# Depthwise convolution on sixteen 32x32 TensorE tiles, two row tiles of the FFN quantised by row out of PSUM, three scalings on GpSimd

## The diff under test

- The diagonals are 32x32. A call takes four blocks, gives each a PSUM bank of its own, and issues for each tap and block four matmuls, so that sixteen 32x32 tiles of the array are addressed in turn; block f has its four groups of 32 channels turned by f mod 4. The weights of the up projection are written turned in the same way (seven rounding instructions instead of six), and the taps are loaded in four turns (four more small loads, ahead of the load of w_down). The last token window is two calls of four blocks instead of four of two.
- Tiles 2 and 3: after the row maximum, ScalarE scales and rounds the transposed rows out of PSUM, TensorE transposes the rounded rows back, and ScalarE or VectorE takes off the rounding constant from PSUM and writes the bf16 operand of the down projection. Their spreading of scales, and the scaling and rounding by VectorE in SBUF, go.
- Tile 1 gets its maximum out of transposed rows too.
- Three of the four scalings of tiles 0 and 1 are done by GpSimd instead of VectorE.
- The orders of calls and the PSUM banks on all engines are set anew, those of attention and context too.

```diff
     RING = 5
     HALVES = ((0, 1, 2, 3), (4, 5, 6, 7))
     WINDOW = ((0, P - 1), (P - 1, 2 * P - 1), (2 * P - 1, 3 * P - 1), (3 * P - 1, L))
 
-    CALLS = (((0, 1, 2, 3), (4, 5, 6, 7)), ((0, 1, 2, 3), (4, 5, 6, 7)), ((0, 1, 2, 3), (4, 5, 6, 7)), ((0, 1), (2, 3), (4, 5), (6, 7)))
+    CALLS = (((0, 1, 2, 3), (4, 5, 6, 7)), ((0, 1, 2, 3), (4, 5, 6, 7)), ((0, 1, 2, 3), (4, 5, 6, 7)), ((0, 1, 2, 3), (4, 5, 6, 7)))
     UP_PARTS = (2, 2, 2, 2)
 
-    ROW_MAX_TILES = (2, 3)
-
-    TAPPED = ()
-    SWAPPED = (1, 3, 5) if TAPPED else (1, 3, 5, 7)
-    UP_STEPS, DOWN_STEPS = 8 + (7 not in SWAPPED), 3
+    ROW_MAX_TILES = (1, 2, 3)
+
+    ROW_QUANT_TILES = (2, 3)
+
+    POOL_SCALED = ((0, 0), (0, 1), (1, 1))
+    UP_STEPS, DOWN_STEPS = 9, 3
 
     with ExitStack() as stack:
...
@@ -267,8 +277,10 @@
             sp.dma_start(ctxT[:, :, :], ctx_cols.rearrange("(k p) t -> p k t", p=P)).then_inc(ctx_loaded, 16)
             sp.dma_start(ctxR[:, :, :], rows(ctx_rows, 0, NC)).then_inc(ctx_loaded, 16)
             sp.dma_start(cw[:, :, :], conv_w).then_inc(conv_loaded, 16)
-            sp.dma_start(cw_swapped[0:Q, :, :], conv_w[Q:P]).then_inc(conv_loaded, 16)
-            sp.dma_start(cw_swapped[Q:P, :, :], conv_w[0:Q]).then_inc(conv_loaded, 16)
+            for turn in range(1, RT):
+                up = turn * ROWS
+                sp.dma_start(cw_turned[up:P, turn - 1, :, :], conv_w[0:P - up]).then_inc(conv_loaded, 16)
+                sp.dma_start(cw_turned[0:up, turn - 1, :, :], conv_w[P - up:P]).then_inc(conv_loaded, 16)
             sp.dma_start(cb[:, :], conv_b).then_inc(conv_loaded, 16)
             sp.dma_start(w_raw[:, KD * F:2 * KD * F].rearrange("p (f n) -> p f n", f=NF),
...
@@ -304,6 +316,13 @@
                 pool.wait_ge(wqk_loaded[k], 16)
                 pool.tensor_copy(by_head(k, s), by_dim(k, s)).then_inc((wq_ready, wk_ready)[s], 1)
 
+            def scale_hidden(t, h):
+                a, e = t * P, (t + 1) * P
+                pool.wait_ge(s2B_ready, spread(t))
+                pool.tensor_tensor(act_out[:, 4 * h:4 * h + 4, a:e], act_out[:, 4 * h:4 * h + 4, a:e],
+                                   s2B[:, a:e].unsqueeze(1).to_broadcast([P, 4, P]),
+                                   ALU.mult).then_inc(pool_scaled, 1)
+
             def mask(t, h):
...
@@ -311,17 +330,15 @@
                 pool.affine_select(out=own, in_=own, compare_op=ALU.is_ge, fill=0.0, base=0,
                                    pattern=[[0, 2 * KD * PAIR], [1, P]], channel_multiplier=-1).then_inc(masked, 1)
 
-            def build_ident64():
-                pool.tensor_tensor(ident64[:, :], ident[:, 0:Q], ident[:, Q:P], ALU.add).then_inc(eye64_ready, 1)
-
             def tap_diagonals(f):
 
                 if f == 0:
-                    pool.wait_ge(conv_loaded, 64)
-                    pool.wait_ge(eye64_ready, 1)
-                taps = cw_swapped if f in SWAPPED else cw
-                pool.tensor_tensor(diags[:, f, :, :], ident64[:, :].unsqueeze(1).to_broadcast([P, 3, Q]),
-                                   taps[:, f, :].unsqueeze(2).to_broadcast([P, 3, Q]),
+                    pool.wait_ge(conv_loaded, 128)
+                    pool.wait_ge(eye32_ready, 1)
+                turn = f % RT
+                taps = cw_turned[:, turn - 1, f, :] if turn else cw[:, f, :]
+                pool.tensor_tensor(diags[:, f, :, :], ident32[:, :].unsqueeze(1).to_broadcast([P, 3, ROWS]),
+                                   taps.unsqueeze(2).to_broadcast([P, 3, ROWS]),
                                    ALU.mult).then_inc(diag_ready, 1)
...
+            var_eps(2, 1)
             row_floor_square(1)
+            rstd(2, 1)
             row_floor(1)
-            var_eps(2, 1)
-            rstd(2, 1)
             var_eps(1, 3)
             rstd(1, 3)
             row_floor_square(2)
+            row_floor(2)
             var_eps(2, 2)
-            row_floor(2)
             rstd(2, 2)
             row_floor_square(3)
             row_floor(3)
             var_eps(2, 3)
             rstd(2, 3)
+            scale_hidden(0, 0)
+            scale_hidden(0, 1)
+            scale_hidden(1, 1)
 
         @block.scalar
...
@@ -506,8 +525,21 @@
                                          ACT.Silu, bias=cb[:, f:f + 1])
                 ins.then_inc(silu_ready, 1)
 
+            def row_quantise(t, h, bank):
+
+                act.wait_ge(row_factor_ready, by_row(t))
+                act.activation(act_out[:, 4 * h:4 * h + 4, t * P:(t + 1) * P],
+                               psum[:, bank, :].rearrange("p (f t) -> p f t", f=4), ACT.Identity,
+                               scale=row_factor[:, t:t + 1], bias=magic[:, 0:1]).then_inc(rows_quantised, 1)
+
+            def rows_back(t, h, bank):
+                act.wait_ge(rows_in_psum, 2 * by_row(t) - 1 + h)
+                act.activation(hq[:, 4 * h:4 * h + 4, t * P:(t + 1) * P],
+                               psum[:, bank, :].rearrange("p (f t) -> p f t", f=4), ACT.Identity,
+                               bias=minus_magic[:, 0:1]).then_inc(row_half_ready[h], 1)
+
             def s2B_copy(t, bank):
-                act.wait_ge(s2_in_psum, t + 1)
+                act.wait_ge(s2_in_psum, spread(t))
...
             token_undo(0)
-            s2B_copy(0, 4)
-            silu(3, 0, 0, 7)
-            silu(3, 0, 1, 5)
-            silu(3, 1, 0, 6)
-            s2B_copy(1, 0)
+            silu(3, 0, 0, 4)
+            silu(3, 0, 1, 7)
+            silu(3, 0, 2, 6)
+            silu(3, 0, 3, 0)
+            silu(3, 1, 0, 5)
+            silu(3, 1, 1, 2)
+            silu(3, 1, 2, 3)
+            s2B_copy(1, 7)
+            silu(3, 1, 3, 4)
             token_undo(1)
-            silu(3, 1, 1, 4)
-            silu(3, 2, 0, 5)
-            silu(3, 2, 1, 7)
-            silu(3, 3, 0, 0)
-            silu(3, 3, 1, 1)
             token_undo(2)
+            row_quantise(2, 0, 6)
+            row_quantise(2, 1, 4)
             token_undo(3)
-            s2B_copy(2, 4)
-            s2B_copy(3, 6)
+            row_quantise(3, 0, 7)
+            row_quantise(3, 1, 2)
+            rows_back(2, 1, 4)
+            rows_back(3, 1, 7)
...
+
+            def build_ident32():
+                dve.wait_ge(consts_ready, 3)
+                dve.tensor_reduce(ident32[:, :], ident[:, :].rearrange("p (r c) -> p c r", c=ROWS), AX.X,
+                                  ALU.add).then_inc(eye32_ready, 1)
...
@@ -693,22 +746,16 @@
 
             def floor_up():
 
-                src = w_part.rearrange("p (k f h c) -> p k f h c", k=KD, h=2, c=Q)
-                dst = w_up_q[:, :, :].rearrange("p k (f h c) -> p k f h c", h=2, c=Q)
-                last = SWAPPED[-1] + 1
+                src = w_part.rearrange("p (g r c) -> p g r c", r=RT, c=P)
+                dst = w_up_q[:, :, :].rearrange("p k n -> p (k n)").rearrange("p (g r c) -> p g r c", r=RT, c=P)
                 dve.wait_ge(quantise_up, 2)
-                for k in range(KD):
-                    dve.tensor_scalar(dst[:, k, 0:NF:2, :, :].rearrange("p f h c -> p f (h c)"),
-                                      src[:, k, 0:NF:2, :, :].rearrange("p f h c -> p f (h c)"),
+                for turn in range(RT):
+                    up = turn * ROWS
+                    dve.tensor_scalar(dst[:, :, turn, up:P], src[:, :, turn, 0:P - up],
                                       -1.0, None, ALU.max).then_inc(quantise_up, 1)
-                for h in range(2):
-                    for k in range(KD):
-                        dve.tensor_scalar(dst[:, k, 1:last:2, 1 - h, :], src[:, k, 1:last:2, h, :],
+                    if up:
+                        dve.tensor_scalar(dst[:, :, turn, 0:up], src[:, :, turn, P - up:P],
                                           -1.0, None, ALU.max).then_inc(quantise_up, 1)
-                if last < NF:
-                    dve.tensor_scalar(dst[:, :, NF - 1, :, :].rearrange("p k h c -> p k (h c)"),
-                                      src[:, :, NF - 1, :, :].rearrange("p k h c -> p k (h c)"),
-                                      -1.0, None, ALU.max).then_inc(quantise_up, 1)
 
             def floor_down():
...
@@ -805,16 +850,30 @@
                 dve.wait_ge(token_max_clipped, t + 1)
                 dve.reciprocal(sc4[:, t:t + 1], mq4[:, t:t + 1]).then_inc(token_scale_ready, 1)
 
+            def row_quant_factor(t):
+                dve.wait_ge(token_scale_ready, t + 1)
+                dve.tensor_scalar(row_factor[:, t:t + 1], sc4[:, t:t + 1], 127.0, None,
+                                  ALU.mult).then_inc(row_factor_ready, 1)
+
+            def rows_back(t, h, bank):
+                dve.wait_ge(rows_in_psum, 2 * by_row(t) - 1 + h)
+                dve.tensor_scalar(hq[:, 4 * h:4 * h + 4, t * P:(t + 1) * P],
+                                  psum[:, bank, :].rearrange("p (f t) -> p f t", f=4), -MAGIC, None,
+                                  ALU.add).then_inc(row_half_ready[h], 1)
+
             def scale_hidden(t, h):
```

(231 more changed lines are left out.)

262 lines of the change are left out of this document (100 added, 162 removed).

## The computation

```python
def act_quant(x):                       # per token
    scale = 127.0 / clip(max(abs(x), axis=-1, keepdims=True), 1e-05)
    return clip(round(x * scale), -128, 127) / scale

def ffn(x):                             # x: 512 x 256 on each core, after layernorm
    h = act_quant(x) @ weight_quant(w1).T            # 512 x 1024
    h = depthwise_conv1d(h, conv_w, conv_b)          # 3 taps along the tokens, each channel by itself
    h = silu(h)
    return act_quant(h) @ weight_quant(w2).T         # 512 x 256

x = x + attention(layernorm(x))         # 16 heads of 16, causal, squared scores, divided by their sum
x = x + gelu_gate_mix(layernorm(x))     # two products with a 512 x 256 context, gated
x = x + ffn(layernorm(x))
```

## The kernel as it stood

| engine | busy us | share of the span | instructions |
|---|---|---|---|
| TensorE matmul (PE) | 87.0 | 91% | 1266 |
| TensorE weight load (PEld) | 72.3 | 75% | 1266 |
| VectorE (DVE) | 60.5 | 63% | 146 |
| ScalarE (ACT) | 55.9 | 58% | 114 |
| GpSimd (POOL) | 32.0 | 33% | 67 |

### Profiler output for the unedited kernel

How to read it: one execution, slowest core, us unless ns; L and a number is a source line. 1 busy time by engine, 2 the same in 40 slices (tenths; PEclk the granted TensorE clock), 3 DMA queues, 4 the chain that set the end, 5 groups by cost and what they waited for, 6 DMA issues and landing times.

```text
span 96.0 us, 3060 instructions; the slowest of 8 cores (93.7 to 96.0 us)
## 1 busy us (share of the span) xinstructions
PE 87.0 (91%) x1266; PEld 72.3 (75%) x1266; DVE 60.5 (63%) x146; ACT 55.9 (58%) x114; POOL 32.0 (33%) x67
## 2 busy tenths in 40 slices
PE   5998599999999999999999999999999989991580
PEld 5987389787768677697969899799889968971350
DVE  1324719699805055333569369885789979999921
ACT  6043165788668698696987533348977776603000
POOL 6663609299980034700180307260060000000000
PEclk9999999999999999999999999999999999999655
DMA  2989989920000000000000000000000000003011
GB/s 47 131 259 262 344 242 286 328 90 0 7 0 0 7 3 0 7 0 0 3 0 7 0 0 0 7 0 0 7 0 7 7 0 0 0 7 104 6 55 55
DMA packets 4541, 5.46 MB, mean 57 GB/s; under 512 B 688, under 2 KB 3760, under 8 KB 4528
## 3 DMA queue, kind: packets, MB, share of 16 engines
q1 hardware_dynamic: 4528, 5.27, 19.7%
HBM read 4.75 MB, written 0.52 MB: 55 GB/s over the span
## 4 chain that ended last, share of the span: by engine, by line
PE 73%; DVE 13%; DMA 8%; SPq 2%; issue 1%
PE psum L974 25%; PE psum L1025 11%; PE psum L1044 10%; PE psum L1133 9%; DMA wv<-w_v 8%; PE psum L1091 8%; DVE act_out L811 5%; PE psum L979 3%; PE psum L1165 3%; DVE mx L793 3%; PE psum L1053 2%; DVE hq L818 2%; SPq L256 1%; DVE hs L775 1%; DVE xn L824 1%
## 5 line engine op out<-in xcount | busy, mean ns | idle before, releaser
L423 ACT ACTIVATE A<-psum 128x1024 f32<-128x1024 f32 x20 | 19.5, 1022 | 5.9 <-PE psum L1025 5.7
L1133 PE MATMUL psum<-hs,diags 64*64 64x128 f32 (+2 forms) x384 | 11.9, 272 | 0.0
L1025 PE MATMUL psum<-qT,kT 32*128 32x256 f32 x160 | 11.5, 400 | 0.0
L505 ACT ACTIVATE act_out<-psum,cb 128x128 f32<-128x128 f32 (+2 forms) x32 | 9.6, 368 | 3.0 <-PE psum L1133 2.8
L311 POOL TENSOR_SCALAR_AFFINE_SELECT A<-A 128x1024 f32<-128x1024 f32 x8 | 9.6, 1222 | 4.2 <-ACT A L423 4.1
L1133 PEld LDWEIGHTS psum<-hs,diags 64*64 64x64 f32 x384 | 10.4, 132 | 0.8 <-issue 0.3
L1044 PE MATMUL psum<-A,V 128*32 128x128 f32 x320 | 10.2, 275 | 0.0
L284 POOL TENSOR_SCALAR ve<-mv 128x1 f32<-128x1 f32 x12 | 3.0, 247 | 21.0 <-DVE mv L640 20.8
L1044 PEld LDWEIGHTS psum<-A,V 128*32 128x32 f32 x320 | 8.3, 110 | 2.2 <-issue 2.2
L1025 PEld LDWEIGHTS psum<-qT,kT 32*128 32x128 f32 x160 | 7.2, 184 | 2.3 <-issue 1.4
L974 PE MATMUL psum<-xn1T,wqk 128*128 128x128 f32 x64 | 8.1, 278 | 0.4 <-POOL wqk L305 0.4
(11 more groups left out here) (104 smaller groups left out, 152.9 us busy)
## 6 DMA issues: line engine op xcount, KB each, us to landing
act_out<-w_up SPq DMA_DIRECT2D x1, 1024.0 KB, 10.2
act_out<-w_down SPq DMA_DIRECT2D x1, 1024.0 KB, 9.4
wqk_raw<-w_qk SPq DMA_DIRECT2D x2, 256.0 KB, 4.2
ctxT<-ctx_cols SPq DMA_DIRECT2D x1, 512.0 KB, 11.5
ctxR<-ctx_rows SPq DMA_DIRECT2D x1, 512.0 KB, 12.4
out<-xn SPq DMA_DIRECT2D x4, 128.0 KB, 1.8
x_in<-x SPq DMA_DIRECT2D x2, 128.0 KB, 3.9
x_in<-x SPq DMA_DIRECT2D x1, 256.0 KB, 6.5
```

Of the source, the lines that this page charges most:

```text
L423: act.activation(A[:, c % RING, 2 * h:2 * h + 2, :, :, :].rearrange("p r m e n -> p (r m e n)"), psum[:, 2 * h:2 * h + 2, :].rearrange("p ...
L505: ins = act.activation(act_out[:, f, a:e], bank_view(bank, w, c, b)[:, n, :], ACT.Silu, bias=cb[:, f:f + 1])
L1025: ins = pe.matmul(psum[:, r, m * 2 * P:(m + 1) * 2 * P], kT[row:row + ROWS, j, m, :], qT[row:row + ROWS, t, m, :, :].rearrange("p e t -> p ...
L1133: ins = pe.matmul(bank_view(bank, w, c, b)[col:col + Q, n, :], diags[row:row + Q, f, tap, :], hs[row:row + Q, f, a + tap:e + tap], start=( ...
```

## On the chip

The kernel now needs 6.4% more time.

The kernel after took 104.06 us (103.44 to 106.43), the kernel before beside it 97.64 us: ratio 1.064, 95% interval 1.054 to 1.073. It is slower by about 6.2 us.

What follows compares the result with a forecast made beforehand. TensorE, with VectorE nearly full, was taken to bound this part up to 78 us, then VectorE. From 97.6 us, 2.5 us for the convolution and 3.8 us for the end were subtracted: 91.3 us, between 88.8 and 94.8 us.

Steps and rivals of the forecast that it cites:

- the convolution saves 2.5 us: Convolution: twice the instructions but sixteen tiles at once, a call falling from about 1.4 to 0.8 or 1.1 us; 2.5 us taken.
- The rival that was given 8 in 100: Convolution: 28 ns spacing limits issue, not the array; 768 instructions need 21 us, kernel about 103 us; slower given 0.08.
- the end saves 3.8 us: End, tiles 2 and 3: VectorE loses 4.4 us in all, some given back as waits between engines; 3.8 us saved.
- the new orders, put at nothing: Attention: the new orders leave TensorE as full as before, so they change the time by nothing.
- The four small loads ahead of w_down: Tap loads: four extra ones delay w_down by perhaps 2 us, ahead of work with slack, so nothing.

## Afterwards

### Why the prediction was wrong

The prediction was 91.3 us; the kernel took 104.06 us, slower than before.

**The main cause.** The convolution on 32x32 tiles doubles its matmul instructions from 384 to 768, and each comes with a weight load. TensorE gets its instructions in blocks of 256, and where it stood still for them they came 3.4 to 4.0 us apart: the transfer of the next block started 1.2 to 1.7 us after the block before had been begun, took about 0.9 us, and TensorE went on 1.2 to 1.5 us after it had landed. When TensorE runs through 256 in less, it stands still, with no semaphore to wait for. In the kernel after this happened five times inside the convolution, 3.8 us in all on the slowest core and 2.7 to 3.9 us on the eight. With the 64x64 matmuls of the kernel before issued as 32x32 ones and nothing else changed, it took 105.29 us instead of 97.8 us: 5.3 us of standstills and 2.0 us of longer convolution, which make up the 7.3 us by which the last convolution came later. With 64x64 tiles put back into the kernel after it took 100.86 us, 3.2 us less, and the standstills were gone. A kernel with nothing but tiled products stopped, once a first run of 164 to 268 matmuls was over, after each 128 pairs of weight load and matmul, at 32x32 and 64x64 tiles and at 128 and 32 columns. It did not stop where the array itself used up a block in 3.6 to 3.7 us: at 64x64 with 128 columns, and at 64x64 with 32 columns once the clock was at half.

Medians of the eight cores, in us, show where the time went:

| kernel | first convolution starts | to the end of the last convolution | from there to the end of the span |
|---|---|---|---|
| before | 61.36 | 20.12 | 12.94 |
| after | 61.80 | 26.03 | 13.09 |
| before, with 32x32 matmuls alone | 61.89 | 26.85 | 13.36 |
| after, with 64x64 tiles put back | 62.61 | 21.65 | 13.22 |
| before, with row quantising of tiles 2 and 3 alone | 61.66 | 20.12 | 12.04 |

The stretch of the convolutions is 5.9 us longer in the kernel after, and 4.4 us of that go with the tiles.

The Trainium skill, in "Runtime: NRT & Kernel Launch", section "Instruction fetch mechanics", says that an engine's instructions are refilled in 16 KiB blocks of 256. The trace agrees: 13 transfers of 16 KB for 3342 instructions. The same section holds that a block boundary is mostly hidden; in this stretch it wasn't, 0.4 to 1.1 us at each of five.

**First step that failed: the convolution saves 2.5 us.** I read 27 ns for each further 64x64 instruction as streaming of the array, which holds (28.4 ns at 128 columns, 15.6 ns at 32). But I concluded that sixteen tiles at once would shorten a call from 1.4 us to 0.8 or 1.1 us, and put no term for the supply of instructions into the sum. A call took 1.48 us even without a standstill. In the kernel with products alone a 32x32 instruction at 128 columns took 14.3 ns and a 64x64 one 28.4 ns: half the time each, twice the number, nothing won. Instead of saving 2.5 us the tiles cost 3.2 us of the kernel's time in the new order and 7.5 us in the old one. What holds a 32x32 instruction at 14.3 ns is open: at 32 columns it took 9.1 ns, so it isn't issue alone, and a quarter of the columns didn't give a quarter of the time.

**The rival that was given 8 in 100.** It said that 28 ns for each instruction might be a limit of supply and that the time would then be about 103 us. That its time came out near is in part luck: it charged the convolution 10 us and kept the 3.8 us saved at the end, where the convolution's stretch grew by 5.9 us and the end saved nothing. Its mechanism was nearly right: the limit is not on the single instruction but on the block, 3.73 us for 128 pairs, 29 ns each in the mean. The array's time for a 64x64 matmul, 28.4 ns, lies just under that. Two limits at the same number can't be told apart by that number, and I took the one that favoured the change.

**Second step that failed: the end saves 3.8 us.** I counted 4.4 us of work taken off VectorE as if the end were VectorE's work alone. In the kernel after the end took 13.1 us instead of 12.9 us. Put alone into the kernel before, row quantising saved 1.5 us: the right direction, less than half the size, and about 1.3 us of that was the clock. The kernel before had its slowest core at half clock for the last products (2.76 us instead of the 1.50 us of a core at full clock); with row quantising TensorE had work in that stretch, nearly every core kept 2.4 GHz, and spans were 93.2 to 94.2 us instead of 93.7 to 96.0 us. Between cores at full clock the way from the row maxima to the last output was 0.2 us shorter. Behind the row scale of tile 3 came two ScalarE passes of 1.45 us together, an eviction of 0.59 us, products and transposes of 1.06 us, another eviction of 0.70 us and products of 0.62 us, one after the other. The three scalings on GpSimd, put alone into the kernel before, cost 0.9 us instead of saving three scalings of 0.64 us. While GpSimd ran, a rounding on VectorE took 1.49 us instead of 0.42 us and a scaling 1.77 us instead of 0.64 us; a row maximum out of PSUM took its usual 0.69 us beside GpSimd, on another core of the kernel after. Both slow operations began second, and ended 0.3 to 0.6 us after the GpSimd scaling beside which they began. Where VectorE's scaling began 0.03 us ahead of GpSimd's, it kept its 0.69 us and GpSimd's took 1.78 us instead of 1.27 us. The Trainium skill, in "GPSIMD Engine Reference", section "Specifications", tells of such contention with VectorE's instructions that have two SBUF inputs or run in a two-port mode; the trace agrees for the scaling, which has two SBUF inputs, and shows it for the rounding, which has one.

**Third, the new orders, put at nothing.** I only asked whether TensorE stays as full as before in attention, and had no term for the new orders of the FFN. The two other parts, each alone, came to -1.6% and +0.9%; the kernel after with 64x64 tiles is nevertheless 3.3% slower than before. The remaining 4% belong to the new orders with the third row-maximum tile, or to how the parts meet in them. By the table 1.2 us lie ahead of the first convolution, 1.5 us in the stretch of the convolutions, and 1.2 us behind it against row quantising alone. Of the first, about 0.8 us came only with the 64x64 tiles, whose up weights VectorE writes in 2.85 us instead of 2.0 us, on the path in the new order. The trace of the slowest core shows the rest: its convolutions span 21.5 us instead of 20.1 us, with one wait for a silu and the transposes of tile 1 in between; the row scale of tile 2 is ready 5.2 us after the last convolution instead of 3.0 us with row quantising alone, behind a scaling of 1.77 us stretched by GpSimd; and then all 16 transposes back and the 16 products of tiles 2 and 3 stand in one row on TensorE. Its last stretch in the chain of waits:

```profile
90.23 1.09 PE psum L1209 x4
91.32 0.85 PE psum L1232 x4
92.17 0.85 PE psum L1209 x4
93.02 0.80 PE psum L1232 x4
93.82 0.87 PE psum L1209 x8
94.70 0.44 PE psum L1232 x4
...
95.14 1.05 PE psum L1232 x8
```

That is 5.95 us of TensorE up to the last output, where the kernel before has 2.76 us; both stretches are on cores whose clock had fallen in part. On a core of the kernel after at full clock the same stretch takes 4.5 us, against 1.50 us before. Which of these weighs how much was not tried by itself, so this part is read from the trace, not shown. Nor do the parts simply add: the 32x32 tiles lengthened the stretch of the convolutions by 6.7 us in the old order and by 4.4 us in the new one.

**What held.** The four small loads ahead of w_down and the orders of attention showed no clear cost: the first convolution began at 61.8 us instead of 61.4 us (medians of the cores), and kernels in the order of before began it at 61.4 to 61.9 us.

### What to carry to other kernels

Before splitting a matmul into smaller tiles, count TensorE's instructions in the stretch, weight loads included, and divide their number by 256. Here each such block needed 3.4 to 4.0 us, so a pair of weight load and matmul cost about 29 ns in a long run, even where the array needed half of that. Holes put down to "issue" in the middle of a run of matmuls, at equal counts of instructions, are the sign of it. A run that puts one part back can undo another with it, so compare the stretches and not only the total: here the total showed 3.2 us where the stretch of the convolutions showed 4.4 us. And work moved from a busy engine to an idle one is worth its time only if the new chain through several engines is shorter and the idle engine doesn't slow the busy one.

### What the runs showed of the hardware that I had not expected

- TensorE stood still after each 256 instructions or so for 0.4 to 2.7 us, with restarts 3.4 to 4.0 us apart, in tile sizes 32x32 and 64x64.
- Sixteen 32x32 tiles in float32 at 128 columns took 14.3 ns for an instruction, half of the 28.4 ns of four 64x64 tiles, so a diagonal product gained nothing from the smaller tile.
- Two kernels were within 0.2 us of each other at the end on cores at full clock. The one that gave TensorE work there was still 1.5 us faster by the slowest core, as the last twelve products of the other took 2.76 us at 1.2 GHz instead of 1.50 us at 2.4 GHz.
- A VectorE rounding in SBUF beside a GpSimd scaling took 1.38 to 1.49 us instead of 0.42 us; GpSimd's own scaling took 1.27 to 1.78 us. By the times the operation that began second waited for the first: a VectorE scaling took 1.77 us when it began second and 0.69 us when it began 0.03 us ahead.
